# Gates of two head pairs spread at a time on 64-row tiles, and four of eight experts as plain float32

**Trace summary.** The page is one execution under the profiler, slowest core; times in us unless marked ns, Lnnn a source line. Parts: engine busy times, 40 slices in busy tenths (PEclk is TensorE's granted clock), DMA queues, the critical chain, the costliest instruction groups (busy, mean ns, idle before and its releaser), DMA issues.

```text
span 463.6 us, 8749 instructions
## 1 busy us (share of the span) xinstructions
PE 414.6 (89%) x3288; PEld 290.6 (63%) x3288; DVE 338.4 (73%) x646; ACT 226.4 (49%) x570; POOL 323.4 (70%) x383
## 2 busy tenths in 40 slices
PE   0864699999999999999998989789999999999965
PEld 0553378688687786886877657445555556556543
DVE  2535788889888888898888876477877685885723
ACT  1386337547566485474564535445443344254331
POOL 4124477877777778778788979757897696796621
PEclk9955779999999999999999999889999999999979
DMA  8900000000000000000020035300000000000000
GB/s 292 363 2 1 1 1 1 1 1 2 2 1 1 1 3 1 3 1 3 1 91 1 2 95 177 93 1 1 0 1 0 1 2 0 1 12 1 1 12 23
DMA packets 5306, 13.91 MB, mean 30 GB/s; under 512 B 784, under 2 KB 1936, under 8 KB 5264
## 3 DMA queue, kind: packets, MB, share of 16 engines
q1 hardware_dynamic: 5264, 13.35, 8.4%
HBM read 12.83 MB, written 0.52 MB: 29 GB/s over the span
## 4 chain that ended last, share of the span: by engine, by line
PE 70%; DVE 10%; POOL 10%; ACT 5%; issue 3%; DMA 1%; DVEq 0%; SPq 0%; POOLq 0%; ACTq 0%
PE ps L738 8%; PE ps L729 6%; PE ps L557 5%; PE ps L559 5%; PE ps L558 5%; PE ps L752 4%; PE ps L540 4%; PE ps L745 4%; PE ps L744 4%; PE ps L625 4%; POOL gy L1530 3%; PE ps L475 3%; PE ps L565 3%; PE ps L590 3%; POOL gy L1532 2%
## 5 line engine op out<-in xcount | busy, mean ns | idle before, releaser
L1243 DVE TENSOR_TENSOR gy<-ps,gate 128x512 f32<-128x512 f32 x128 | 85.3, 684 | 24.7 <-PE ps L559 14.5
L1530 POOL TENSOR_TENSOR gy<-gy 128x512 f32<-128x512 f32 x64 | 83.7, 1308 | 16.5 <-DVE gy L1243 16.4
L1596 POOL TENSOR_TENSOR g_lo<-gy,g_hi 128x512 fp32r<-128x512 f32 x54 | 71.3, 1333 | 24.1 <-ACT g_hi L1070 23.7
L1462 DVE TENSOR_TENSOR gy<-ps,oT_all 128x512 f32<-128x512 f32 x88 | 59.3, 686 | 26.4 <-PE ps L729 22.7
L1070 ACT ACTIVATE g_hi<-gy 128x512 fp32r<-128x512 f32 x54 | 33.9, 630 | 54.9 <-DVE gy L1462 42.8
L557 PE MATMUL ps<-wv_hi,srcT_hi 128*128 128x512 f32 x128 | 59.4, 464 | 1.3 <-issue 0.6
L729 PE MATMUL ps<-goT_all,late_w 128*128 128x512 bf16 x128 | 50.2, 398 | 3.1 <-DVE gy L1462 3.1
L1532 POOL TENSOR_TENSOR gy<-gy 128x256 f32<-128x256 f32 x64 | 48.4, 756 | 5.0
L558 PE MATMUL ps<-wv_lo,srcT_hi 128*128 128x512 f32 x128 | 51.5, 403 | 0.0
L559 PE MATMUL ps<-wv_hi,srcT_lo 128*128 128x512 f32 x128 | 51.5, 402 | 0.0
L744 PE MATMUL ps<-g_hi,wo_lo 128*128 128x512 f32 x80 | 45.7, 572 | 0.5 <-ACT g_hi L1070 0.5
(11 more groups left out here) (206 smaller groups left out, 876.8 us busy)
## 6 DMA issues: line engine op xcount, KB each, us to landing
oT_all<-in_Wv SPq DMA_DIRECT2D x8, 512.0 KB, 11.3
big_w<-in_Wo SPq DMA_DIRECT2D x8, 512.0 KB, 3.5
x_all<-in_x SPq DMA_DIRECT2D x1, 512.0 KB, 3.6
c_all<-in_ctx SPq DMA_DIRECT2D x1, 512.0 KB, 4.4
gy<-in_mask SPq DMA_DIRECT2D x1, 512.0 KB, 6.4
Wq_sb<-in_Wq SPq DMA_DIRECT2D x1, 512.0 KB, 7.2
Wk_sb<-in_Wk SPq DMA_DIRECT2D x1, 512.0 KB, 8.0
late_w<-in_const_sel SPq DMA_DIRECT2D x1, 512.0 KB, 3.4
```

The lines of the kernel that those rows point to most:

```text
L1243: dve.tensor_tensor(gy[:, h % 4], Y[h % 2].rearrange("p (e n) -> p e n", e=E), gate[:, i % 2, 0, h, :].unsqueeze(2).broadcast_to([P, E, HD ...
L1462: dve.tensor_tensor(g_ring[s % RING], BC[s % 3], oT_all[:, s // E, hf * HTOK:(hf + 1) * HTOK], ALU.mult).then_inc(p_gm.sem, 1)
L1530: pool.tensor_tensor(g[:, :, 0:4, :], g[:, :, 0:4, :], g[:, :, 4:8, :], ALU.add).then_inc(f_es.sem, 1)
L1596: pool.tensor_tensor(g_lo[:, q % 4, :], g_ring[s % RING], g_hi[:, q % 4, :].bitcast(F32), ALU.subtract).then_inc(p_lo.sem, 1)
```

**Starting point.**

- median of 3 runs: 463.69 us (463.56 to 465.47)
- profiled execution, its own time: 465.39 us
- its span in the profile: 463.6 us
- mean granted TensorE clock: 0.947
- PE busy: 414.6 us (89%)
- VectorE busy: 338.4 us (73%)
- GpSimd busy: 323.4 us (70%)
- ScalarE busy: 226.4 us (49%)

**Computes.**

```python
D, H, P, E, K, F = (128, 16, 64, 8, 2, 512)      # 1024 tokens, float32

def _gate(x, Wsel):
    s = jax.nn.sigmoid(jnp.einsum('bsd,hed->bhse', x, Wsel))
    _, idx = jax.lax.top_k(s, K)
    mask = jax.nn.one_hot(idx, E, dtype=s.dtype).sum(-2)
    return s * mask

def _moe_attn(x, Wq, Wk, Wv, Wo, Wsel_v, Wsel_o):
    ...
    o = jnp.einsum('bhst,bhtp->bhsp', att, v)
    go = _gate(x, Wsel_o)
    return jnp.einsum('bhsp,bhse,hepd->bsd', o, go, Wo)

src = _ln(src + _moe_attn(src, ...))
src = _ln(src + jax.nn.relu(src @ W1 + b1) @ W2 + b2)
```

**Patch.** Two spreads, for the same place in the sequence of two neighbouring head pairs, are issued together: one reads rows 0 to 63 and the other rows 64 to 127 of the gates and of the 0/1 matrix, and each writes its own bank. Banks for spread gates are now 1, 6, 7 and 3. The steps alternate between the two pairs of heads (a quad of heads), and direct and split steps alternate with them. Four experts are direct instead of three. The last tile's attention output moves from banks 2, 3, 4 to 4, 5, 2, and the early feed-forward pieces have one bank for hidden values instead of two, with new waits and a new order. The wait for the split output weights comes once for two pairs of heads.

```diff
@@ -298,9 +298,13 @@
         def proj(half):
             return (T, A)[half].rearrange("p (h n) -> p h n", h=H)
 
-        def o_banks():
-            return (ps[:, 2:4, 0:7 * (HD + 1)].rearrange("p a (h d) -> p a h d", h=7),
-                    ps[:, 4, 0:2 * (HD + 1)].rearrange("p (h d) -> p h d", h=2))
+        def o_bank_of(i):
+            return (4, 5, 2) if i == TILES - 1 else (2, 3, 4)
+
+        def o_banks(i):
+            a, _, c = o_bank_of(i)
+            return (ps[:, a:a + 2, 0:7 * (HD + 1)].rearrange("p a (h d) -> p a h d", h=7),
+                    ps[:, c, 0:2 * (HD + 1)].rearrange("p (h d) -> p h d", h=2))
 
         def gt_bank(i):
             return ps[:, 2 if i == TILES - 1 else 4, 0:2 * P].bitcast(BF16)
@@ -340,8 +344,8 @@
         f_y, f_vg, f_es = sem("f_y", H), sem("f_vg", H), sem("f_es", 3 * H // 2)
 
         STEPS = HP * E
-        DIRECT = 3
-        ORDER = (0, 3, 4, 1, 5, 6, 2, 7)
+        DIRECT = 4
+        ORDER = ((0, 1, 2, 3, 4, 5, 6, 7), (4, 5, 6, 7, 0, 1, 2, 3))
         PER_PAIR = E - DIRECT
         SPLIT_STEPS = HP * PER_PAIR
         LATE = 2
@@ -356,8 +360,9 @@
         def early_tails(s, at, tail):
 
             for n in range(2):
-                if s - TAIL_SHIFT * n in at:
-                    tail(n, at.index(s - TAIL_SHIFT * n))
+                for k, t in at:
+                    if s - TAIL_SHIFT * n == t:
+                        tail(n, k)
 
         def late_tails(steps, tail):
 
@@ -365,13 +370,20 @@
                 tail(QUARTERS - 2, k)
                 tail(QUARTERS - 1, k)
 
+        def step(s):
+
+            quad, j = s // (2 * E), s % (2 * E)
+            return quad, j % 2, ORDER[j % 2][j // 2]
+
         def direct(s):
 
-            return ORDER[s % E] < DIRECT
+            return step(s)[2] < DIRECT
 
         def splits(s):
 
             return sum(not direct(t) for t in range(s + 1))
+
+        LAST_SPLIT = max(s for s in range(STEPS) if not direct(s))
 
         t_acc, t_rt, t_bn, t_mv = [quarter_sem(*a) for a in (("t_acc",), ("t_rt",), ("t_bn", QT), ("t_mv", QT))]
         t_r, t_z, t_zt, t_y1 = [quarter_sem(*a) for a in (("t_r", 2), ("t_z", QT), ("t_zt",), ("t_y1",))]
@@ -392,11 +404,11 @@
         g_ring += [x_att[:, 8 * k:8 * k + 8, :].rearrange("p h s -> p (h s)") for k in range(RING - 4)]
         wo_now = big_w[:, :, :].rearrange("p (a b) n -> p a (b n)", b=2).rearrange("p a (e n) -> p a e n", e=E)
         acc = [ps[:, 0, :], ps[:, 5, :]]
-        BC = [ps[:, 1, :], ps[:, 6, :], ps[:, 7, :]]
+        BC = [ps[:, 1, :], ps[:, 6, :], ps[:, 7, :], ps[:, 3, :]]
 
         def tail_banks(n):
 
-            a, h0, h1 = (1, 6, 7) if n == QUARTERS - 1 else (4, 2, 3)
+            a, h0, h1 = (1, 6, 7) if n == QUARTERS - 1 else (4, 2, 3) if n == QUARTERS - 2 else (4, 2, 2)
             return ps[:, a, 0:QTOK], [ps[:, h0, 0:QTOK], ps[:, h1, 0:QTOK]]
 
         def columns(n):
@@ -622,7 +634,7 @@
                 for n in range(H // 2 * half, H // 2 * (half + 1)):
                     for b in range(2):
                         h, rows = (n + H // 2 * b) % H, slice(SEQ * b, SEQ * b + SEQ)
-                        mm = pe.matmul(ps[rows, 2 + h // 7, (HD + 1) * (h % 7):(HD + 1) * (h % 7 + 1)],
+                        mm = pe.matmul(ps[rows, o_bank_of(i)[h // 7], (HD + 1) * (h % 7):(HD + 1) * (h % 7 + 1)],
                                        att[rows, h, :], v[rows, h, :], start=True, stop=True)
                 if half == 1:
                     mm.then_inc(f_pv.sem, 1)
@@ -723,16 +735,20 @@
             tile(TILES - 2, TILES - 3, TILES - 1, None)
             tile(TILES - 1, TILES - 2, None, None)
 
-            def spread(hf, s):
-                if s >= 3:
+            def spread_two(hf, s):
+                if s >= 4:
                     pe.wait_ge(p_gm.sem, p_gm.at(hf, s - 2))
-                pe.matmul(BC[s % 3], sel[:, s // E % 2 * E + ORDER[s % E], :],
-                          goT_all[:, s // 16, hf * HTOK:(hf + 1) * HTOK],
-                          start=True, stop=True).then_inc(p_bc.sem, 1)
+                for k in (s, s + 1):
+                    quad, pair, e = step(k)
+                    rows = slice(HD * pair, HD * pair + HD)
+                    pe.matmul(BC[k % 4], sel[rows, pair * E + e, :],
+                              goT_all[rows, quad, hf * HTOK:(hf + 1) * HTOK], start=True,
+                              stop=True).then_inc(p_bc.sem, 1)
 
             def main(hf, s):
 
-                hp, e = s // E, ORDER[s % E]
+                quad, pair, e = step(s)
+                hp = 2 * quad + pair
                 if direct(s):
                     pe.wait_ge(p_gm.sem, p_gm.at(hf, s + 1))
                     pe.matmul(acc[hf], wo_now[:, hp, e, :], g_ring[s % RING], start=False, stop=False,
@@ -748,9 +764,10 @@
             def low(hf, s):
 
                 q = splits(s) - 1
+                quad, pair, e = step(s)
                 pe.wait_ge(p_lo.sem, p_lo.at(hf, q + 1))
-                pe.matmul(acc[hf], wo_part[0][:, s // E, ORDER[s % E], :], g_lo[:, q % 4, :], start=False,
-                          stop=(s == STEPS - 1), skip_group_check=True).then_inc(p_low.sem, 1)
+                pe.matmul(acc[hf], wo_part[0][:, 2 * quad + pair, e, :], g_lo[:, q % 4, :], start=False,
+                          stop=(s == LAST_SPLIT), skip_group_check=True).then_inc(p_low.sem, 1)
 
             def experts(hf, beside):
 
@@ -758,14 +775,14 @@
                 for t in range(HT):
                     pe.matmul(acc[hf][:, P * t:P * t + P], z2_t[:, t, :], ident, start=(t == 0), stop=False,
                               skip_group_check=True)
-                for s in range(AHEAD):
-                    spread(hf, s)
+                for s in range(0, AHEAD, 2):
+                    spread_two(hf, s)
                 for s in range(STEPS + LATE):
-                    if s + AHEAD < STEPS:
-                        spread(hf, s + AHEAD)
+                    if s % 2 == 0 and s + AHEAD < STEPS:
+                        spread_two(hf, s + AHEAD)
                     if s < STEPS:
-                        if hf == 0 and s % E == 0:
-                            pe.wait_ge(wo_split.sem, s // E + 1)
+                        if hf == 0 and s % (2 * E) == 0:
+                            pe.wait_ge(wo_split.sem, 2 * (s // (2 * E)) + 2)
                         main(hf, s)
                     if s >= LATE and not direct(s - LATE):
                         low(hf, s - LATE)
@@ -792,7 +809,9 @@
             def tail_hidden(n, k):
                 if k == 0:
                     pe.wait_ge(*t_y1.at(n))
-                if k >= 2:
+                if n < QUARTERS - 2 and k >= 1:
+                    pe.wait_ge(*t_relu.at(n, k))
+                if n >= QUARTERS - 2 and k >= 2:
                     pe.wait_ge(*t_relu.at(n, k - 1))
                 pe.matmul(tail_banks(n)[1][k % 2], W1_sb[:, P * k:P * k + P], y1T[:, columns(n)], start=True,
                           stop=True).then_inc(t_h.of(n), 1)
@@ -834,7 +853,8 @@
             pe.wait_ge(loads["ff"].sem, 16 * FF_LOADS)
             pe.wait_ge(f_otev.sem, f_otev.at(last))
             pe.wait_ge(f_got.sem, f_got.at(last))
-            experts(1, lambda s: early_tails(s, (1, 7, 14, 15, 16, 17, 18, 19, 20, 21, 24), tail))
+            experts(1, lambda s: early_tails(s, (
+                (0, 1), (1, 7), (2, 14), (3, 16), (6, 17), (4, 18), (7, 19), (5, 20), (8, 21), (9, 22), (10, 25)), tail))
             late_tails(11, tail)
 
 
@@ -940,7 +960,7 @@
 
             def d_o_out(i):
                 act.wait_ge(f_rcs.sem, f_rcs.at(i))
-                wide_o, last_o = o_banks()
+                wide_o, last_o = o_banks(i)
                 act.activation(o_sb[:, 0:14, :].rearrange("p (a h) d -> p a h d", a=2), wide_o[:, :, :, 0:HD],
                                ACT.Copy).then_inc(f_on.sem, 1)
                 act.activation(o_sb[:, 14:16, :], last_o[:, :, 0:HD], ACT.Copy).then_inc(f_on.sem, 1)
@@ -1109,7 +1129,7 @@
             act.wait_ge(loads["ff"].sem, 16 * FF_LOADS)
             tail_take(0)
             tail_take(1)
-            experts(1, lambda s: early_tails(s, (13, 16, 17, 18, 19), tail))
+            experts(1, lambda s: early_tails(s, ((0, 13), (1, 16), (2, 18), (3, 20), (4, 22)), tail))
             tail_take(2)
             tail_take(3)
             late_tails(5, tail)
@@ -1459,8 +1479,10 @@
                     if s < RING and hf == 1:
                         dve.wait_ge(p_main.sem, p_main.at(0))
                         dve.wait_ge(p_lo.sem, p_lo.at(0))
-                    dve.tensor_tensor(g_ring[s % RING], BC[s % 3],
-                                      oT_all[:, s // E, hf * HTOK:(hf + 1) * HTOK], ALU.mult).then_inc(p_gm.sem, 1)
+                    quad, pair, e = step(s)
+                    dve.tensor_tensor(g_ring[s % RING], BC[s % 4],
+                                      oT_all[:, 2 * quad + pair, hf * HTOK:(hf + 1) * HTOK],
```

(5 more changed lines are left out.)

**Outcome.** The kernel after took 470.24 us in the median of 4 runs (469.53 to 471.48), the kernel before beside it 464.58 us (4 runs, 463.56 to 465.82).

What follows compares the result with a forecast made beforehand. The prediction took TensorE to bound the output phase: -11.5 us for paired spreads, +2.7 for direct products and +1 for the tails sum to -7.8 us. It forecast 455.5 us, range 451 to 462.

Steps and rivals of the forecast that it cites:

- TensorE sets the pace of the output phase: Output phase: TensorE is busy 20.00 us of 20.00 in two stretches, so a step's TensorE cost counts almost in full.
- The spreads of a pair overlap: Output phase: 64 pairs on separate row halves, each costing what one spread does, so 64 x 0.23 = 14.7 us go.
- The cost of changing between full and 64-row matmuls, with weight loads an estimated 0.05 us a pair: Spread pairs: weight loads and changes between half and full tiles lose an estimated 0.05 us a pair, leaving 11.5 us saved.
- the forecast took 11.5 us off: Spread pairs: the saving left from 14.7 us after an estimated 0.05 us a pair for weight loads and tile changes.
- the score matmuls on 64-row tiles, 46 in 1.51 us: Score matmuls already in the kernel: 33 ns each, taken to suggest that 64-row tiles overlap.
- The strongest counter-case: Spreads: row tiles run in turn, saving nothing; with dearer direct products and waits, 467.5 us; slower by over 0.5%: chance 0.07.
- A direct expert costs TensorE 0.17 us more, 2.7 us in all: Output phase: 16 of 80 split steps turn direct, 0.86 us for a product against 0.69, +2.7 us on TensorE.
- this trims the drain: End of the kernel: a direct last step trims a little off the drain, with no size given.
- VectorE keeps up: Output phase: two VectorE products need 1.37 us against about 1.8 us for a pair of TensorE steps.
- The 1 us that was put down for the tails: Early tails: sharing one hidden bank and waiting for each relu costs perhaps 1 us.

**Why the prediction was wrong.**

**The main cause.** Each time TensorE goes from full 128-row matmuls to 64-row ones and back, about 0.30 us are lost. Two 64-row spreads that run on top of each other save 0.23 us. The kernel makes this trip 60 times, 58 of them for a single pair of spreads, so such a pair loses 0.07 to 0.08 us. With the spreads put back to full rows and the pairing, the four banks, the four direct experts and the new tails kept, the kernel took 464.94 us instead of 470.24: the ratio to the kernel before went from 1.0115 to 1.000.

**TensorE sets the pace of the output phase: right.** It stayed busy for 20.00 us of 20.00 in the stretches looked at, and 0.08 us more in a pair of steps came back in the total: 60 x 0.08 = 4.8 us, where 64-row against full-row spreads measured 5.3.

**The spreads of a pair overlap: right.** One 64-row spread alone between full matmuls cost 0.51 to 0.53 us, and two together 0.53. The Trainium skill's page "TensorE: Matmul & The Clock Gate", Part 3 (Packing small matmuls), says that matmuls on different row groups start within some 4 ns of each other; the traces agree, with 3 to 4 ns between the two of a pair and no measurable cost for the second.

**The cost of changing between full and 64-row matmuls, with weight loads an estimated 0.05 us a pair: this step failed.** No row stood behind the 0.05. It measured 0.30 us, six times as much. It lies in three gaps of 0.10 us, each beside the 0.23 us between ordinary matmuls: before the spreads (0.33), behind them (0.32), and at the matmul behind that (0.56 instead of 0.45 after a plain float32 product). In full mode the next weights are loaded while the matmul before runs. Behind the 64-row spreads that load starts together with its matmul, 0.32 us after the spreads, and PEld was idle for 0.23 us before it. With 64 x 0.23 = 14.7 us saved and 60 x 0.30 = 18.0 lost, the pairs cost 3.3 us net by this sum, where the forecast took 11.5 us off. The sum is coarse, since a trip loses 0.07 or 0.08 us as the difference of two larger numbers. Against full rows 5.3 us (give or take 1.5) were measured, and 4.9 us stand in the traces at the spreads. The Trainium skill's page "TensorEngine Tiling (Array Packing)", section Tiling Modes (Key Properties), has this rule: a change of tiling mode, and not of the tile alone, drains TensorE. The traces here agree, as far as modelled ends can show it, since at each change the next matmul starts 0.07 us before the recorded end of the one before instead of 0.16. They give it the price.

**Why the evidence used did not carry.** The forecast took its confidence from the score matmuls on 64-row tiles, 46 in 1.51 us. These come in long rows, with one change of mode for dozens of matmuls, so their mean says nothing of the price of a change. The trace of the kernel before had a sign of it, at both ends of such a row, in this timeline of PE (start, duration, engine, line, operation):

```profile
282.89 0.40 PE L559 MATMUL ps<-wv_hi,srcT_lo 128*128 128x512 f32 x1
283.22 2.08 PE L590 MATMUL ps<-kT,q_T 64*64 64x64 f32 x64
285.23 0.50 PE L557 MATMUL ps<-wv_hi,srcT_hi 128*128 128x512 f32 x1
285.56 0.40 PE L558 MATMUL ps<-wv_lo,srcT_hi 128*128 128x512 f32 x1
285.80 0.40 PE L559 MATMUL ps<-wv_hi,srcT_lo 128*128 128x512 f32 x1
286.04 0.39 PE L557 MATMUL ps<-wv_hi,srcT_hi 128*128 128x512 f32 x1
...
286.74 0.40 PE L611 MATMUL ps<-identb,go 128*128 128x128 bf16 x4
287.23 0.50 PE L557 MATMUL ps<-wv_hi,srcT_hi 128*128 128x512 f32 x1
287.56 0.40 PE L558 MATMUL ps<-wv_lo,srcT_hi 128*128 128x512 f32 x1
```

The scores start 0.33 us after the last full matmul instead of 0.24: the 0.10 us of the way in. The first full matmul behind them takes 0.33 us to the next, the ones after it 0.24: the 0.10 us of the weight load that nothing hid. These two parts of a trip stood in the trace, 0.20 us where the forecast had 0.05, and with them the pairs would have promised 2 us and not 11.5. The second alone is no sign of 64 rows. Full matmuls show it as well where the load before them wasn't hidden, as at 287.23 behind four short full-row ones.

**The strongest counter-case named the right side and the wrong mechanism.** It said that the two tiles would run one after the other, for 467.5 us. They overlap completely, 3 to 4 ns apart; the time came out slower still, because the way there and back costs more than that overlap is worth.

**A direct expert costs TensorE 0.17 us more, 2.7 us in all: overstated.** With full rows, going from four direct experts to three took 464.94 to 463.62 us, 1.3 us by the medians and 0.7 by the ratios (give or take 1.3). The cost of a step stands in the trace (0.86 us for a direct product, 0.69 for the three of a split one). Part of what is missing from the 2.7 us is seen. Over full rows TensorE was idle before its spreads and low products for 5.4 us with three direct experts and 4.4 with four, in one profiled execution of each. And at the end of the second half it waited 0.51 and 0.42 us for the last split steps' parts in the kernel before, and not at all after, where the last step is direct; so the forecast was right that this trims the drain. What else is given back stays open.

**VectorE keeps up: right.** It waited longer for spreads than before, 29.4 against 22.7 us in the largest group, and its product took 683 ns against 686. Nor did the pairing and the new tails cost anything that shows. With full rows and three direct experts, so with only the pairing, the four banks and the new tails left of the change, the kernel took 463.62 us, a ratio of 0.9984 (0.9965 to 1.0003). The 1 us that was put down for the tails was not found, though the tails were never measured alone.

**What settles the mechanism.** The kernel before, with each of its 128 spreads over 64 rows by itself and no overlap to gain from, took 498.52 us in one run, 33.7 more than before: there are 120 trips, 0.28 us each, and nothing against them. With the same matmuls as in the changed kernel, but four spreads to a trip, the kernel took 464.05 us, 6.2 less than with two. The same grouping over full rows had a ratio of 1.0044, so grouping alone costs about 2 us. So in fours, 64 rows beat 128 by about 2.8 us (give or take 1.6), and in twos they lose 5.3. The sign hangs on how many matmuls share a change of mode. The break-even lies between two and four matmuls to a trip; three were not run.

**What to carry to other kernels.**

Small-tile matmuls pay by the trip: count how often the order of work goes from full to partial tiles and back, and set the price of that (here 0.30 us) against the overlap that one trip gains (here 0.23 us for two matmuls of 512 columns). The mean of a long row of small matmuls doesn't hold this price. Look at the distance of starts at both ends of such a row, and at whether the weight load of the first full matmul is still hidden.

**What the runs showed of the hardware.**

- A stay in 64-row bf16 matmuls between full 128-row ones lost about 0.30 us of TensorE at a granted clock of 1.00, with one, two or four matmuls in it (one: 1.22 us for a split step instead of 0.92; two: 0.53 instead of 0.23; four: 0.74 instead of 0.46, the two overlapped pairs alone). Over all stays of a trace it was 0.28 us for one spread (33.8 us in 120 stays).
- Two 64-row matmuls on rows 0 to 63 and 64 to 127 started 3 to 4 ns apart.
- A 64-row spread alone was no shorter than a full one: its record lasts 388 ns where the full one's lasts 390 ns (modelled ends). In the kernel with four to a stay the second pair starts 0.22 us after the first, as full spreads do.
- "Busy" hides such a loss. From 380 to 400 us PE was busy for 20.00 us in the changed kernel and in the one with full-row spreads alike, with 74 matmul records in the one and 79 in the other. From 310 to 330 us it was 77 and 79, from 420 to 440 us 74 and 77. The sequence of steps is the same, but it lies 2 to 6 us earlier in the second, so single windows differ by more than the 4% of a pair of steps (2.08 instead of 2.00 us).
